# A selective scan whose second half is held reversed, with totals added on VectorE

### What is the reference?

```python
dA = jnp.einsum('bld,dn->bldn', delta, A)
dB_u = jnp.einsum('bld,bld,bln->bldn', delta, u, B)
dA_shift = jnp.concatenate([dA[:, 1:], jnp.zeros_like(dA[:, :1])], axis=1)
dA_cumsum = jnp.exp(jnp.flip(jnp.cumsum(jnp.flip(dA_shift, axis=1), axis=1), axis=1))
xs = jnp.cumsum(dB_u * dA_cumsum, axis=1) / (dA_cumsum + 1e-12)
y = jnp.einsum('bldn,bln->bld', xs, C)
return y + u * D
```

### What does the change do?

The second half of each sequence is held with its tokens in reverse order across the partitions, so that its last token lies on partition 0 and its first on partition 127. Its running sum is then a product with the other triangle (`upfrom`), and the first half's total, which the first half's sum has on partition 127, is added by one VectorE operation to partition 127 of the second half's inputs; the operation runs on partitions 96 to 127 (`EDGE`), with a per-partition scalar (a column of the identity) that is 0 on all but the last. The product with `ones` in `scan_sums` is gone. The chunks of the two halves alternate. The reversal is made by products with a reversing matrix `flip`: for the transpose of `u`, for a reversed copy of `u` in `scan_dpre`, and back in `late_sum` and `scan_yT`, which now also adds `u * D` there, in place of a GpSimd addition. `du` is made in two operations, and TensorE's `scan_R` waits for it. Three constant matrices are made at the start.

```diff
--- before.py
+++ after.py
@@ -139,11 +139,12 @@
...
+    EDGE = slice(P - 32, P)
@@ -160,13 +161,17 @@
-        ident = sb("ident", [P, P])
+        ident_pad = sb("ident_pad", [P, T * P])
+        ident = ident_pad[:, 0:P]
...
+        upfrom = sb("upfrom", [P, P])
+        below = sb("below", [P, P])
+        flip = sb("flip", [P, P])
@@ -222,9 +227,9 @@
-        ysum = sb("ysum", [P, 4 * D])
+        ysum = sb("ysum", [P, T, 4 * D])
-        uD_b = sb("uD_b", [P, 2, T, P])
+        uD_b = sb("uD_b", [P, 3, T, P])
@@ -505,7 +510,8 @@
 
         def quarter(k):
 
-            return k // 4, slice((k % 4) * 512, (k % 4 + 1) * 512), range((k % 4) * 4, (k % 4) * 4 + 4)
+            q = k // T
+            return k % T, slice(q * 512, (q + 1) * 512), range(q * 4, q * 4 + 4)
 
         block = ctx.enter_context(nc.Block())
 
@@ -627,6 +636,15 @@
 
             pool.affine_select(out=after[:], in_=after[:], compare_op=ALU.is_gt, fill=0.0, base=0,
                                pattern=[[-1, P]], channel_multiplier=1).then_inc(c_pool, 1)
+
+            pool.affine_select(out=flip[:], in_=flip[:], compare_op=ALU.not_equal, fill=1.0, base=1 - P,
+                               pattern=[[1, P]], channel_multiplier=1).then_inc(c_pool, 1)
+
+            pool.affine_select(out=upfrom[:], in_=upfrom[:], compare_op=ALU.is_ge, fill=0.0, base=0,
+                               pattern=[[-1, P]], channel_multiplier=1).then_inc(c_pool, 1)
+
+            pool.affine_select(out=below[:], in_=below[:], compare_op=ALU.is_gt, fill=0.0, base=0,
+                               pattern=[[1, P]], channel_multiplier=-1).then_inc(c_pool, 1)
             pool.wait_ge(w_attn, W_ATTN)
             pool.wait_ge(w_scan, W_SCAN)
 
@@ -652,41 +670,34 @@
 
             def scan_sum(b, k):
 
-                c = k // 4
+                c = k % T
+                total = ysum[:, c]
                 pool.wait_ge(*scan_dve.at(f"X{k}", b))
-                if k % 4 == 1:
-                    if c:
-                        pool.wait_ge(*scan_pool.at("y0", b))
-                    else:
-                        wait_latest(pool, (scan_pool, "y1", b - 1))
-                    pool.tensor_tensor(ysum[:], rec_slot(k - 1), rec_slot(k), ALU.add).then_inc(*scan_pool.done(f"add{k}"))
+                if k // T == 1:
+                    wait_latest(pool, (scan_pool, f"y{c}", b - 1))
+                    pool.tensor_tensor(total, rec_slot(k - T), rec_slot(k), ALU.add).then_inc(*scan_pool.done(f"add{k}"))
                     return
-                pool.wait_ge(*scan_pool.at(f"add{k - 1}", b))
-                pool.tensor_tensor(ysum[:], ysum[:], rec_slot(k), ALU.add).then_inc(*scan_pool.done(f"add{k}"))
-                if k % 4 == 3:
+                pool.wait_ge(*scan_pool.at(f"add{k - T}", b))
+                pool.tensor_tensor(total, total, rec_slot(k), ALU.add).then_inc(*scan_pool.done(f"add{k}"))
+                if k + T >= CHUNKS:
                     pool.wait_ge(*scan_pool.at(f"add{k}", b))
-                    pool.tensor_tensor(ysum[:, 0:2 * D], ysum[:, 0:2 * D], ysum[:, 2 * D:4 * D],
+                    pool.tensor_tensor(total[:, 0:2 * D], total[:, 0:2 * D], total[:, 2 * D:4 * D],
                                        ALU.add).then_inc(*scan_pool.done(f"half{c}"))
                     pool.wait_ge(*scan_pool.at(f"half{c}", b))
                     wait_latest(pool, (scan_pe, "yT", b - 2))
-                    pool.tensor_tensor(y_b[:, b % 2, c], ysum[:, 0:D], ysum[:, D:2 * D], ALU.add).then_inc(*scan_pool.done(f"y{c}"))
+                    pool.tensor_tensor(y_b[:, b % 2, c], total[:, 0:D], total[:, D:2 * D], ALU.add).then_inc(*scan_pool.done(f"y{c}"))
 
             def scan_rest(b):
 
                 pool.wait_ge(*scan_dve.at("u", b))
-                if late(b - 2):
-                    pool.wait_ge(*late_pe.at("Y7", b - 2 - LATE))
+                if late(b - 3):
+                    pool.wait_ge(*late_pe.at("Y7", b - 3 - LATE))
                 else:
-                    wait_latest(pool, (scan_pool, "yD", b - 2))
-                pool.tensor_tensor(uD_b[:, b % 2], u_s[:], D_s[:].unsqueeze(1).broadcast_to([P, T, P]),
+                    wait_latest(pool, (scan_pe, "yT", b - 3))
+                pool.tensor_tensor(uD_b[:, b % 3], u_s[:], D_s[:].unsqueeze(1).broadcast_to([P, T, P]),
                                    ALU.mult).then_inc(*scan_pool.done("uD"))
                 pool.tensor_tensor(X[:, b], X[:, b], bout_s[:].unsqueeze(1).broadcast_to([P, T, P]),
                                    ALU.add).then_inc(*scan_pool.done("xb"))
-
-            def scan_skip(b):
-                pool.wait_ge(*scan_pool.at("y1", b))
-                y = y_b[:, b % 2]
-                pool.tensor_tensor(y, y, uD_b[:, b % 2], ALU.add).then_inc(*scan_pool.done("yD"))
 
             def scatter_rows(ly, g, n):
 
@@ -731,16 +742,11 @@
                         scan_exponents(c, 0)
                     if half == 0 and ct is not None:
                         pool.wait_ge(*scan_dve.at(f"P{CHUNKS - 1}", ct))
-                    if half == 0 and ct is not None and not late(ct):
-                        scan_sum(ct, 5)
-                    if half == 2 and ct is not None and not late(ct):
-                        scan_sum(ct, 6)
-                    if half == 4 and ct is not None and not late(ct):
-                        scan_sum(ct, 7)
-                        scan_skip(ct)
+                    if half in (0, 2, 4) and ct is not None and not late(ct):
+                        scan_sum(ct, 5 + half // 2)
                     if half == 6 and c is not None:
                         scan_rest(c)
-                    if half in (8, 10, 12) and cm is not None and not late(cm):
+                    if half in (10, 12, 14) and cm is not None and not late(cm):
                         scan_sum(cm, half // 2 - 3)
                     for ly, g in scatter_of(n):
                         total = slots_of(ly, g)
@@ -833,7 +839,7 @@
                 if late(b - 1):
                     act.wait_ge(*late_pe.at(f"Y{k}", b - 1 - LATE))
                 else:
-                    wait_latest(act, (scan_pool, f"add{k + (k % 4 == 0)}", b - 1))
+                    wait_latest(act, (scan_pool, f"add{k if k >= T else k + T}", b - 1))
                 act.activation(rec_slot(k), exp_slot(k), ACT.Ln, bias=scan_eps[:]).then_inc(*scan_act.done(f"L{k}"))
 
             def scan_r(b, k):
@@ -1033,11 +1039,13 @@
                                          op1=ALU.add).then_inc(*scan_dve.done("delta"))
                 dve.wait_ge(*scan_dve.at("delta", b))
                 wait_latest(dve, (scan_dve, f"P{CHUNKS - 1}", b - 2))
-                dve.tensor_tensor(du_b[:, b % 2], delta[:], u_s[:], ALU.mult).then_inc(*scan_dve.done("du"))
+                dve.tensor_tensor(du_b[:, b % 2, 0], delta[:, 0], u_s[:, 0], ALU.mult)
+                dve.wait_ge(*scan_pe.at("dpre", b))
+                dve.tensor_tensor(du_b[:, b % 2, 1], delta[:, 1], ma[:, 3 * P:4 * P], ALU.mult).then_inc(*scan_dve.done("du"))
 
             def scan_inputs(b, k):
 
-                c, _, states = quarter(k)
+                c, s, states = quarter(k)
                 bc, du = bc_b[:, b % 2], du_b[:, b % 2]
                 dve.wait_ge(*scan_act.at(f"L{k}", b))
                 if k == 0:
@@ -1046,7 +1054,14 @@
                 for n in states:
                     e = exp_slot(k)[:, (n % 4) * D:(n % 4 + 1) * D]
                     last = dve.scalar_tensor_tensor(out=Pw[:, c, n * D:(n + 1) * D], in0=e, scalar=bc[:, c, n:n + 1], in1=du[:, c, :], op0=ALU.mult, op1=ALU.mult)
-                last.then_inc(*scan_dve.done(f"P{k}"))
+                if c == 0:
+                    last.then_inc(*scan_dve.done(f"P{k}"))
+                    return
+                last.then_inc(*scan_dve.done(f"own{k}"))
+                dve.wait_ge(*scan_pe.at(f"S{k - 1}", b))
+                dve.wait_ge(*scan_dve.at(f"own{k}", b))
+                dve.scalar_tensor_tensor(out=Pw[EDGE, c, s], in0=sc[2 + (k - 1) % 2][EDGE], scalar=ident[EDGE, P - 1:P], in1=Pw[EDGE, c, s],
+                                         op0=ALU.mult, op1=ALU.add).then_inc(*scan_dve.done(f"P{k}"))
 
             def scan_weigh(b, k):
 
@@ -1366,7 +1381,8 @@
                 else:
                     ma_free(n)
                 pe.wait_ge(*scan_dve.at("u", b))
-                transposes(ma, u_s, scan_pe, "uT")
+                pe.transpose(ma[:, 0:P], u_s[:, 0, :], ident[:])
+                pe.matmul(ma[:, P:2 * P], u_s[:, 1, :], flip[:], start=True, stop=True).then_inc(*scan_pe.done("uT"))
 
             def scan_xdbl(b):
 
@@ -1379,14 +1395,15 @@
 
             def scan_dpre(b):
                 pe.wait_ge(*scan_act.at("bc", b))
+                pe.matmul(ma[:, 3 * P:4 * P], flip[:], u_s[:, 1, :], start=True, stop=True)
                 token_products(ma, dlrT, wdt_s, scan_pe, "dpre")
 
             def scan_R(b):
 
-                pe.wait_ge(*scan_dve.at("delta", b))
```

(41 more changed lines are left out.)

### What does the profiler show before the change?

The page is one execution under the profiler, slowest core; times in us unless marked ns, Lnnn a source line. Parts: engine busy times, 40 slices in busy tenths (PEclk is TensorE's granted clock), DMA queues, the critical chain, the costliest instruction groups (busy, mean ns, idle before and its releaser), DMA issues. The chain is left out here.

```text
span 1300.1 us, 19803 instructions
## 1 busy us (share of the span) xinstructions
PE 1045.4 (80%) x5797; PEld 788.8 (61%) x5797; DVE 851.1 (65%) x2958; ACT 718.9 (55%) x2042; POOL 539.6 (42%) x588
## 2 busy tenths in 40 slices
PE   3567599768998878898985769889899999789883
PEld 2345478646766534466763457767677787577773
DVE  2667766676878878688778666565556676556331
ACT  2888777767867747577564434444345444332220
POOL 3200310144535456644356857234262445635142
PEclk9956579966989865699887689999899999889896
DMA  8400066204433000334210046435555464465782
GB/s 244 143 1 1 23 200 202 85 24 130 138 110 117 7 13 16 110 116 135 80 59 15 29 152 196 141 103 163 160 171 163 151 208 141 140 183 176 242 278 94
DMA packets 109723, 157.89 MB, mean 121 GB/s; under 512 B 10064, under 2 KB 79696, under 8 KB 109488
## 3 DMA queue, kind: packets, MB, share of 16 engines
q1 hardware_dynamic: 96736, 136.34, 34.1%
q0 software_dynamic: 8528, 18.19, 4.5%
q10 hardware_dynamic: 4352, 2.10, 0.6%
HBM read 129.52 MB, written 31.26 MB: 124 GB/s over the span
## 5 line engine op out<-in xcount | busy, mean ns | idle before, releaser
L650 POOL TENSOR_TENSOR rings<-Rs_b,Abc 128x512 f32<-128x512 f32 x128 | 163.2, 1277 | 331.9 <-DVE Pw L1048 331.2
L864 ACT ACTIVATE hid<-h_bank 128x512 f32<-128x512 f32 x191 | 113.1, 597 | 272.7 <-PE h_bank L1492 272.7
L792 ACT ACTIVATE sc_bank<-sc_bank,nmx_b 128x256 f32<-128x256 f32 x512 | 228.3, 449 | 52.3 <-DVE nmx_b L993 51.5
L1406 PE MATMUL sc_bank<-Pw,upto 128*128 128x512 f32 x256 | 161.5, 716 | 85.2 <-DVE Pw L1048 84.8
L1492 PE MATMUL h_bank<-xT,wring 128*128 128x128 f32 x1528 | 212.3, 296 | 21.2 <-DVE xT L1176 11.7
L1492 PEld LDWEIGHTS h_bank<-xT,wring 128*128 128x128 f32 x1528 | 194.7, 206 | 36.8 <-DVE xT L1176 21.4
L1501 PE MATMUL h_bank<-wring,hid 128*128 128x128 f32 x1528 | 196.2, 283 | 8.4 <-ACT hid L864 8.3
L993 DVE TENSOR_REDUCE nmx_b<-sc_bank 128x2 f32<-128x512 f32 x256 | 170.8, 683 | 40.9 <-PE sc_bank L1346 40.6
L1185 DVE COPY eos<-h_bank 128x128 f32<-128x128 f32 x191 | 54.1, 289 | 213.4 <-PE h_bank L1501 205.3
L1501 PEld LDWEIGHTS h_bank<-wring,hid 128*128 128x128 f32 x1528 | 184.8, 196 | 11.3 <-ACT hid L864 10.0
L701 POOL DMA_INDIRECT xg<-xnb,pos x128 | 126.8, 991 | 104.6 <-DVE pos L1152 48.9
(11 more groups left out here) (173 smaller groups left out, 1445.0 us busy)
## 6 DMA issues: line engine op xcount, KB each, us to landing
wring<-wcat SPq DMA_DIRECT2D x191, 512.0 KB, 4.4
stage<-xg SPq DMA_DIRECT2D x41, 256.0 KB, 6.0
yg<-eos SPq DMA_DIRECT2D x41, 256.0 KB, 5.7
wcat<-in_w SPq DMA_DIRECT2D x16, 256.0 KB, 5.8
xg<-stage SPq DMA_DIRECT2D x2, 1536.0 KB, 12.2
X<-in_x SPq DMA_DIRECT2D x16, 128.0 KB, 5.7
xg<-xnb,pos POOLq DMA_INDIRECT x128, 2.3
gbuf<-yg,pos POOLq DMA_INDIRECT x128, 3.5
```

What stands on the lines that cost most here:

```text
L650: pool.tensor_tensor(exp_slot(k).rearrange("p (n d) -> p n d", d=D), Rs[:, c].unsqueeze(1).broadcast_to([P, 4, D]), Abc[:, s].rearrange("p ...
L792: last = act.activation(s[:, c * L:(c + 1) * L], s[:, c * L:(c + 1) * L], ACT.Exp, bias=nmx_b[:, b % 2, c, r:r + 1], accum_out=Z_b[:, b % ...
L864: act.activation(hid[:, b % 2], hb[b % 2][:], ACT.Relu).then_inc(*run_act.done(f"h{b}", r))
L1406: last = pe.matmul(sc[2 + k % 2][:], w[:], v, start=(m == 0), stop=(m == len(products) - 1))
```

### What were the times without the change?

| | |
|---|---|
| median of 3 runs | 1301.45 us (1300.99 to 1303.22) |
| the profiled execution | 1301.83 us, span in the profile 1300.1 us, mean granted TensorE clock 0.854 |
| TensorE products (PE) busy | 1045.4 us, 80% of the span |
| VectorE (DVE) busy | 851.1 us, 65% |
| ScalarE (ACT) busy | 718.9 us, 55% |
| GpSimd (POOL) busy | 539.6 us, 42% |
| the scan's sums (L1406), from first to last | 316.8 to 1193.1 us |

### What did the forecast say?

While the scan runs, TensorE and VectorE hold each other in turn, in a loop through `Pw`. Gains of 13 and 20 us less 9 make 24; less 4, the forecast is 1281 us, between 1261 and 1301.

### What happened to the run time?

Run time went up by 1.8%.

The changed kernel takes 1325.92 us (median of 9 runs, 1319.38 to 1329.31), the one before 1301.95 us in the same comparison: a ratio of 1.0177, with a 95% interval of 1.0156 to 1.0198. That is 23 us slower (20 to 26 us on 1301.45). Each ratio is taken against the kernel before measured beside that run, so the plain difference of two medians from different comparisons can be off by some microseconds.

The account below looks back on a forecast made before the run.

Parts of the forecast that it names:

- Where VectorE and TensorE were taken to be level (early): About 40 of the 64 second-half chunks: the loop gains 1.02 - 0.69 = 0.33 us each, 13 us.
- took off 4 us for the addition's wait and the clock together: 4 us taken off the gain for VectorE's wait on its own result and slower clock after longer idling.
- Late in the scan, where TensorE is nearly full: The other 24 second-half chunks could give back up to 24 us of removed products; 20 us counted.
- had named this place: The 64 added VectorE operations, about 44 us, stand between `Pw` and the sum.
- The reversal was to add about 9 us: Reversal in `scan_dpre` (16 times) and two extra products in `scan_yT` (7 times) add about 9 us to TensorE.
- The addition's wait for the preceding sum: Should cost little, since VectorE has by then mostly waited for something TensorE does later.
- The strongest contrary case, 1319 us: Level stretch: removed product hidden, every addition lengthens VectorE's side; 44 and 9 us against gain of 35; slower 0.13.

### Why was the prediction wrong: the addition cost time in every stretch, and the product's removal gave back only part of its own?

The prediction was 1281 us, 20 us faster, with a range of 1261 to 1301; measured were 1325.92 us, 23 us slower. The main cause is the VectorE addition: it costs 39 us (34 to 45), by the kernel that leaves it out and so has neither addition nor product, which took 1280.53 us. The product that it replaces gave back only 31 us (22 to 40) of its 65 us of TensorE time: with the product put back in place of the addition the kernel took 1315.57 us. The reversal that the exchange needs costs another 12 us (9 to 16), by the kernel before with the reversal alone, 1316.08 us.

The reversed kernel with the product is 15 us above the kernel before; less 31 for the product, plus 39 for the addition, is 23. These close by construction, since the same runs stand on both sides. In a second pair the product was present beside the addition (a product of zeros of the same size, 1362.35 us): there the product counts for 44 us and the addition for 52. On VectorE itself the additions with their waits take 55 us.

Point by point, with "early" for the stretch from the first to the tenth sequence's scan and "late" for the one from there to the last:

- Where VectorE and TensorE were taken to be level (early), each chunk was to gain 1.02 us of product less 0.69 us of addition, 0.33 us. This step failed, on the product's side. The addition cost 0.66 us a chunk there, close to what was forecast, but the product's removal gave 0.47 us and not 1.02. The exchange lost 0.19 us a chunk.
- The product gave so little because TensorE's other products ran longer, and not because TensorE waited more: over the span its idle time is 267 us without the product and 266 with it, and its busy time fell by 42 us in place of 65. Early, the busy time fell by 12 us where the 36 products removed there make 37, and the granted clock was 0.78 without the product and 0.84 with it. With the addition present early busy time differed by 21 of 37 us, at 0.79 and 0.82. Records of one kind of product show the two levels of the clock (1.2 and 2.4 GHz): in the kernel after, a sum over 512 columns has records of 592 ns at the least and 1224 ns at the most. The prediction took off 4 us for the addition's wait and the clock together; the longer products alone were 20 to 24 us. The Trainium skill, "TensorE: Matmul & The Clock Gate", Part 1, says that "the default state is throttled, and activity releases the throttle." The two pairs agree: in both, the kernel with more work on TensorE had the higher clock over the span (0.862 against 0.839, and 0.852 against 0.841).
- Late in the scan, where TensorE is nearly full, the removed products were to give back 20 us and the additions were counted as nothing, VectorE being busy for 68 of 100 us. The product's part held: 20 us. The addition's part failed: it cost 15 us, 0.64 us a chunk, as much as where VectorE was the fuller engine.
- What made it cost was its place. One kernel kept the operation, with the same input from PSUM and the same waits, but let TensorE and GpSimd go on before it, so that the totals are left out: the operation then cost 12 us in place of 39, and late, by single profiles, 2 us in place of 15. So 28 of the 39 us come from its place between the inputs and what uses them, and the rest from VectorE's time, nearly all of that early. The prediction had named this place, and priced it late by VectorE's share of busy time.
- The Trainium skill, "Perfetto Trace Analysis", § Identifying the Most-Contended Engine, would have the engine with the highest occupancy improved first, and judges TensorE by its weight loads and its share of peak arithmetic instead of the busy time of its products. In the kernel before, the weight loads were busy for 50 of 100 us early against VectorE's 80, and for 79 late against 68. By that rule VectorE, and not TensorE, was the engine to relieve early. The runs agree in sign: by single profiles the exchange lost 7 us early and gained 5 us late.
- The reversal was to add about 9 us. The mechanism was right and the term too small: 12 us (9 to 16). The forecast counted 30 products, which are 60 records; the kernel with the reversal alone has 90 more than the one before, because transposes that were one record each became products of two. The alternating order that goes with the reversal costs 2.5 us, which cannot be told from nothing (-0.4 to 5).
- The addition's wait for the preceding sum was to cost little. This held: VectorE was idle for 6.7 us before all 64 additions together, 0.10 us each, which is the wait for its own result.
- The strongest contrary case, 1319 us, had the early products hidden and the addition on the path in full. It came close to the time, for a reason that is only half right: the addition was nearly on the path in full, but the product's share was lost to the clock more than hidden. Its gain of 35 us is also worked out nowhere; with the early products hidden 24 x 1.02 = 24 us remain, and its own terms then give about 1330 us.

What stays open: the kernel after and the six kernels of the experiments reached the first sequence's scan some 2 to 4 us later than the one before, in the single profile of each, ahead of the first chunk. Whether that is the clock's own variation was not tried. Nor was it separated whether the addition's place costs through TensorE's wait or through GpSimd's, which also waits for it. A way to add the totals for which the sum need not wait was not tried either.

### What carries over to other kernels?

Where engines release each other in a loop, price an operation by its place first: the same VectorE operation cost 12 us beside the path and 39 us on it, at 55 us of engine time. Work taken off a TensorE whose clock moves need not be worth its own length: here 65 us of products left, and 20 to 24 us came back as longer products. Putting 0.76 us on one engine for 1.02 us off the other is therefore not a gain by the difference alone; both sides have to be weighed at their place.

### What was not expected of the hardware?

Removing work from TensorE lowered its granted clock while its idle time stayed at 267 us against 266: from 0.862 to 0.839 over the span in the two profiles, and in four runs of each from 0.862 or more to 0.841 or less. And few partitions did not make the addition cheap: over 512 columns on 32 partitions it took 759 ns, more than the 684 ns of the reduction of 512 columns on 128 partitions by which it had been priced. The two are different operations, so what the number of partitions by itself does is not shown.
